# The order of GpSimd's gathers in a streamed graph network: left rows ahead of layer one's five gathers

### What is the reference?

```python
h = jnp.maximum(_layernorm(x), 0.0)
# layer one
e = leaky_relu((hW @ a[:D])[:, None] + (hW @ a[D:])[None, :])
x = x + elu(softmax(where(adj > 0, e, -1e12)) @ hW)
h = jnp.maximum(_layernorm(x), 0.0)
# layer two
raw = normalize(h @ Wk.T) @ normalize(h @ Wq.T).T
prop = softmax(where(adj > 0, raw, -9e15)) @ h
x = x + 0.5 * (prop if the row has an edge else h) + 0.5 * h
```

### What was edited?

In each of steps 34 to 63 the two or three left gathers of the step move ahead of the wait for the list and the collection, and so ahead of the five gathers of layer one. The power stays last. Nothing else differs.

```diff
@@ -841,6 +841,9 @@
                     pool.wait_ge(lanes_cleared, 1)
                     for p in range(2):
                         pool.wait_ge(stored0[p], 16 * GROUPS // 2)
+                if isinstance(s, int) and first <= s < T:
+                    done = LEFT * EARLY * (s - first) // (T - first)
+                    gather_left(done, LEFT * EARLY * (s - first + 1) // (T - first))
                 if due(s, 4):
                     after(pool, listed, s - 4 + 1)
                     after(pool, collected, s - 6 + 1)
@@ -851,9 +854,6 @@
                 if due(s, 4):
                     for c in range(3, CHUNKS):
                         gather_edges(par, c)
-                if isinstance(s, int) and first <= s < T:
-                    done = LEFT * EARLY * (s - first) // (T - first)
-                    gather_left(done, LEFT * EARLY * (s - first + 1) // (T - first))
                 if due(s, 7) or due(s, 8):
                     after(pool, v_ready, min(s - 7 + 1, T) if isinstance(s, int) else s - 7 + 1)
                     after(pool, norms_kept, s - 8 + 1)
```

### Where does the old version spend its time?

The page is one execution under the profiler, slowest core; times in us unless marked ns, Lnnn a source line. Parts: engine busy times, 40 slices in busy tenths (PEclk is TensorE's granted clock), DMA queues, the critical chain, the costliest instruction groups (busy, mean ns, idle before and its releaser), DMA issues.

```text
span 1162.0 us, 18898 instructions
## 1 busy us (share of the span) xinstructions
PE 838.2 (72%) x4112; PEld 554.9 (48%) x4112; DVE 818.0 (70%) x5660; ACT 857.0 (74%) x1569; POOL 718.6 (62%) x742
## 2 busy tenths in 40 slices
PE   4756778777777887777877877788743667777766
PEld 3533344444444544444444444444523566666665
DVE  5536677787777787777767767777743467887786
ACT  3777788888888898888888888888332357677674
POOL 3213354555454546777777777777767777777774
PEclk9988787888788878878787788787556689899997
DMA  5887999999999999999999999998112222222232
GB/s 203 311 293 289 420 413 384 392 401 379 396 397 389 397 386 388 395 376 394 383 402 388 387 378 386 393 400 338 46 45 63 63 67 71 69 71 73 69 70 53
DMA packets 54706, 325.82 MB, mean 280 GB/s; under 512 B 15065, under 2 KB 23691, under 8 KB 38228
## 3 DMA queue, kind: packets, MB, share of 16 engines
q1 hardware_dynamic: 34132, 285.69, 61.7%
q0 software_dynamic: 20480, 39.16, 12.5%
HBM read 316.08 MB, written 12.85 MB: 283 GB/s over the span
## 4 chain that ended last, share of the span: by engine, by line
DMA 36%; PE 19%; POOL 14%; issue 12%; DVE 11%; ACT 7%; POOLq 0%; SPq 0%; DVEq 0%; ACTq 0%
DMA room<-in_adj 31%; POOL room L816 12%; PE bank L1056 8%; ACT summed_half L939 5%; DMA room<-rows,edge_node 3%; PE bank L1097 3%; PE bank L1134 2%; PE bank L1142 2%; POOL G L822 1%; PE bank L1040 1%; DMA G<-rows,gather_at 1%; DVE room L1496 1%; PE bank L1093 1%; DVE top L1208 1%; ACT room L902 1%
## 5 line engine op out<-in xcount | busy, mean ns | idle before, releaser
L939 ACT ACTIVATE summed_half<-room 128x4096 uint8<-128x4096 int32 x128 | 462.7, 3615 | 83.0 <-DMA room<-in_adj 78.3
L822 POOL DMA_INDIRECT G<-rows,gather_at x320 | 325.1, 1016 | 186.7 <-issue 128.8
L816 POOL DMA_INDIRECT room<-rows,edge_node x320 | 312.5, 976 | 98.0 <-issue 91.9
L1056 PE MATMUL bank<-room,planes 128*128 128x512 fp8e5 x1024 | 333.5, 481 | 7.6 <-DMA room<-in_adj 7.5
L1056 PEld LDWEIGHTS bank<-room,planes 128*128 128x128 fp8e5 x1024 | 118.2, 116 | 195.2 <-issue 124.0
L1134 PE MATMUL bank<-H,away 128*128 (+1 forms) x640 | 98.9, 308 | 79.1 <-DVE away L1251 78.7
L921 ACT ACTIVATE away<-edge_mid,neg_mid 128x256 f32<-128x256 f32 (+1 forms) x256 | 127.8, 547 | 14.7 <-DVE neg_mid L1361 6.8
L1134 PEld LDWEIGHTS bank<-H,away 128*128 128x128 f32 x640 | 86.3, 213 | 91.1 <-issue 69.0
L1496 DVE CUSTOM_DVE_ANT_0 room<-bank,room 128x128 f32<-128x128 f32 x320 | 72.9, 287 | 75.5 <-DMA room<-rows,edge_node 65.3
L1105 PEld LDWEIGHTS bank<-G,collect 128*128 128x128 f32 x640 | 95.7, 226 | 61.4 <-DVE collect L1258 57.3
L1258 DVE TENSOR_SCALAR collect<-lane,edge_row,weight 128x128 f32<-128x128 f32 x320 | 94.4, 353 | 41.9 <-ACT weight L971 41.9
(11 more groups left out here) (154 smaller groups left out, 1382.0 us busy)
## 6 DMA issues: line engine op xcount, KB each, us to landing
room<-in_adj SPq DMA_DIRECT2D x128, 2048.0 KB, 12.9
G<-rows,gather_at POOLq DMA_INDIRECT x320, 6.7
room<-rows,edge_node POOLq DMA_INDIRECT x320, 6.1
rows<-room SPq DMA_DIRECT2D x16, 264.0 KB, 6.4
rows<-row_out SPq DMA_DIRECT2D x16, 264.0 KB, 13.7
X<-in_x SPq DMA_DIRECT2D x8, 512.0 KB, 6.8
out_rows<-hp SPq DMA_DIRECT2D x64, 64.0 KB
w0x<-in_w SPq DMA_DIRECT2D x1, 64.0 KB, 1.8
```

Of the source, the lines that this page charges most:

```text
L816: nc.gpsimd.indirect_dma_start(out=rows, out_offset=None, in_=table, in_offset=bass.IndirectOffsetOnAxis(ap=nodes, axis=0)).then_inc(lande ...
L822: nc.gpsimd.indirect_dma_start(out=G[:, par, c], out_offset=None, in_=rows0, in_offset=bass.IndirectOffsetOnAxis(ap=gather_at[:, par, c:c ...
L939: nc.scalar.activation(summed_half[:], wide[:, i % RING], ACT.Copy, accum_out=entries[:, t, h:h + 1]).then_inc(halves_added, 1)
L1056: last = nc.tensor.matmul(words[par], planes[:, h * BITS // 2 + k], low_byte[:, i % RING, k * WORDS:(k + 1) * WORDS], start=(h == 0 and k ...
```

### What were the times without the change?

| | |
|---|---|
| median of three runs | 1164.83 us |
| the profiled execution: its own time | 1163.68 us |
| its span in the trace | 1162.0 us |
| busy: PE / DVE / ACT / POOL | 72% / 70% / 74% / 62% of the span |
| GpSimd, five gathers of layer one (`G`) | x320, 1016 ns of one |
| GpSimd, left and right rows of layer two (`room`) | x320, 976 ns of one |
| the chain that ended last, largest share | DMA of the adjacency, 31% of the span |

### What was predicted before the run?

Transfers bound the stream at 24.1 us per two steps; the lengthened loop of 25.4 us exceeds that by 1.3, about 19 us over 30 steps, halved to about 10 more: 1174 us predicted, range 1162 to 1188.

### What happened to the run time?

Slower: a run takes 1.5% more time than it did.

The changed kernel took 1181.19 us (median of 4 runs, 1179.59 to 1183.94) against 1164.59 us before: a ratio of 1.0147, 95% interval 1.0125 to 1.0169, so 16.6 us slower. The span of its profiled execution is 1178.0 us, against 1162.0.

The account below looks back on a forecast made before the run.

Parts of the forecast that it names:

- the transfers bound the stream before: Between 350 and 800 us the transfer engines set the pace, with a share of 0.99 in the stretch shown.
- no bytes are saved: In the changed steps the reorder saves no bytes and neither adds nor removes work, so there is little to win.
- Their pace: The transfers' pace in the stream: steps of about 12.05 us, 24.1 us for pairs in the chain of waits.
- the loop of power, left gathers, five gathers, landing and `z`: Loop over two stream steps: 0.2 + 1.1 + 3.8 + 6.6 + 6.8 + 6.9 = 25.4 us, against 21.6 before.
- 6.6 us for the issue of the five: GpSimd's issue of the five gathers after the left gathers, counted as 6.6 us of the loop before landing.
- 6.8 us of landing: Landing of the five gathers in the loop, 6.8 us, the median from issue in the view of DMA issues.
- the excess of about 19 us: Loop over the transfers' pace: 1.3 us per two steps, 0.65 a step, about 19 us over 30 steps.
- halved to 10: Stream's excess of about 19 us cut to about 10, as a less loaded memory should land gathers somewhat earlier.
- a way to no change in time: Rival: gathers land 1.3 us earlier than 6.8, loop under 24.1, time 1164 us; chance of within 0.5%: 0.34.

### Why was the prediction right on the direction and the size?

**The main cause.** The changed kernel is 16.6 us slower because a loop of two steps now sets the pace of the stream, 25.9 us a turn over six turns, where the adjacency's transfers had set about 24.3 (twice 12.13). The power, by which GpSimd raises three numbers (the spans) to -0.5, waits until VectorE has written them; then come the left gathers of layer two, the five gathers of layer one, their landing, VectorE's `z` that reads them, ScalarE's read of half a tile, and the next but one spans. In the round of work that GpSimd repeats, the change in effect moves the power and its wait from behind the left gathers to ahead of them.

The traces show it: between 450 and 800 us `z` waits for its gathers 31.2 us in 20 steps, where it waited once before, and in the chain that ended last (500 to 790 us) the adjacency's transfers fall from 49.8% to 10.2%. A step takes 12.75 us where it took 12.13; over 30 steps that makes 18.6 us, and the stream is 19.1 us longer, of which what follows gives 3 back.

Two things entered this loop by the new order. One is 3.85 us of left gathers between the power and the five. The other is a later landing: read step by step between 500 and 785 us, the last of the five lands 7.1 us after its start in the kernel before (mean of 24 steps) and 8.0 us in the changed one (22 steps). The delay alone, with the landing no later than before, is borne:

| kernel | time, us | against the kernel before |
|---|---|---|
| the changed kernel: three left gathers ahead, same queue | 1181.19 | 1.0147 |
| one left gather ahead, the rest behind | 1164.80 | 0.9998 |
| GpSimd as long busy ahead, the rows' traffic by SyncE's queue | 1160.58 | 0.9968 |
| the changed order with the power taken off GpSimd | 1156.96 | 0.9934 |
| the old order with the power taken off GpSimd | 1153.18 | 0.9917 |

The third row has the delay and nearly the bytes, and the last gather is read 6.65 us after its start; the loop is then 1.1 + 3.85 + 5.3 + 6.65 + 6.9 + 0.3 = 24.1 us, just at the transfers' pace. In the changed kernel the same landing takes 8.1 us in the mean, and up to 9.9; the sum is 25.6 us. In the last two rows GpSimd's round of work is the same, and no wait on the spans stands in it, so the loop is gone.

Why the landing is longer is only in part shown. In the third row the rows come from regular and not from listed places, and the packets of GpSimd's queue are quicker (6.4% of the engines' time for 6.57 MB, against 15.6% for 10.73 MB in the changed kernel and 12.8% for 11.32 MB before, 500 to 790 us). So the five may land later because they stand behind other gathers, or because the packets are slower; that slower packets also cost the adjacency some of its rate isn't excluded either.

The Trainium skill's page "DMA: Bandwidth & Descriptors", section "SWDGE vs HWDGE vs iDMA", says that the queues fed by GpSimd and by the hardware path are different ones, between which each engine goes round, and that a single queue is allocated for GpSimd's path. The runs agree as far as they go: nearly the same traffic put the landing at 8.1 us through GpSimd's queue and 6.65 us through SyncE's.

**Point by point.** That the transfers bound the stream before, and that no bytes are saved, held: both profile pages have 325.82 MB, and nothing was won. Their pace was put at 24.1 us for two steps; over 22 steps it is 24.3.

That the loop of power, left gathers, five gathers, landing and `z` would come out over two steps held, in every link: its turn was put at 25.4 us and took 25.9 over six turns, or 25.5 (twice 12.75) over the stretch from 504 to 792 us.

But that the sum came out so near is luck, as two errors in it cancel. It counted 6.6 us for the issue of the five and 6.8 us of landing behind it. The landing is counted from the start of the last gather, not from its end, so the issue is worth 5.3 us and 1.3 us were counted twice. Put right, with the landing of 6.8, the loop would have been 24.1 us, and no slowdown would have followed. The landing however was 8.1 us, 1.3 more than supposed. Some 0.3 of that is no effect of the change: 6.8 is the median of all five gathers, and the last of them took 7.1 before.

The step that failed is the last one: the excess of about 19 us was halved to 10 because a less loaded memory would land gathers earlier. The rate did fall, from 384 to 369 GB/s, but the gathers landed later, and the stream lost 19.1 us. Without the halving the sum gives 1184 us, 3 us over the measured time.

The prediction named a way to no change in time: landings 1.3 us earlier than 6.8, and a loop under the pace. The run with the left rows on SyncE's queue came out there, at 0.9968 of the kernel before, but with a landing of 6.65 us, hardly earlier; the loop was under the pace because of the 1.3 us counted twice. What the prediction missed is that the landing gets longer with the left gathers straight ahead on the same queue.

### What carries over to other kernels?

Work moved into the idle time ahead of a wait is free only if it isn't between two links of a loop that spans steps; add up the loop, and compare it with the pace of the bound. Here three gathers of 1.28 us ahead cost 16.6 us and one cost nothing, as the slack is used up first and every excess then counts in each turn. In such a sum look at where a view starts to count a transfer, and reckon a gather that follows others on its queue as landing later than its median.

### What did the runs show of the hardware?

A gather of 128 rows of 528 bytes took 1.0 us of GpSimd and 0.3 us to the next. With the memory at about 390 GB/s the last of five was read 6.65 us after its start (median of 23 steps) where the rows of the three ahead of it came by SyncE's queue, and 6.5 us (mean of 13 turns of the chain) where they were no transfers at all; with three more gathers straight ahead on the queue, it took 8.1 us (mean of eight turns), at a lower rate of 369 GB/s. GpSimd's queue then took 15.6% of the engines' time for 10.73 MB, and 12.8% for 11.32 MB in the kernel before. With a pause of GpSimd between the three and the five (2.3 us in the mean, 48.7 us over 21 waits), the median landing of one of the five was 6.8 us, as in the kernel before. The power of 128 x 3 numbers took GpSimd 0.92 us, that of 128 x 6 took 1.32 us.
